# Value quarters in place, merged loads, folded operations, and the inverse lengths of q and k by a power on GpSimd

### Which function is being tuned?

```python
def _layer(x, wqkv, qs, ksc, wo, lg, lb, w1, b1, w2, b2):
    h = shift_token(x)
    q, k, v = jnp.split(h @ wqkv, 3, axis=-1)      # 8 heads of 64
    q = l2norm(q) * qs                             # t / clip(norm(t), 1e-12)
    k = l2norm(k) * ksc
    q, k = rotary_xpos(q, k)
    o = local_attention(q, k, v)
    x = x + o @ wo
    h = shift_token(x)
    h = (h - mean(h)) / sqrt(var(h) + 1e-5) * lg + lb
    a, g = jnp.split(h @ w1 + b1, 2, axis=-1)      # 341 wide each
    return x + (a * gelu(g)) @ w2 + b2
...
x = x + tanh(g_xattn[0]) * _L0_xattn(ctx, _layernorm(x), mask, mask, ...)
x = x + tanh(g_ffn[0]) * _L0_ffn(_layernorm(x), ...)      # _layer twice
x = x + tanh(g_xattn[1]) * _L1_xattn(...)                 # patch depooling
x = x + tanh(g_ffn[1]) * _L1_ffn(...)                     # 8 experts, top 2
x = x + tanh(g_xattn[2]) * _L2_xattn(...)                 # context as keys, values
x = x + tanh(g_ffn[2]) * _L2_ffn(...)                     # ternary weights
x = x + tanh(g_xattn[3]) * _L3_xattn(...)                 # own and context keys
x = x + tanh(g_ffn[3]) * _L3_ffn(...)                     # ternary, convolution, silu
```

### What was edited?

The inverse lengths of q and k move from ScalarE (logarithm, exponential) and the floor on VectorE to GpSimd (maximum, drain, power over 16 columns). The epsilon of the variances comes out of the aggregation of the statistics, through a constant pseudo-group beside them. The value projection is computed as quarters that land on the partitions where attention reads them, so the DMAs between halves are gone; the weights' columns are reordered on the host. The biases of the hidden layer are added by matmuls of bias rows, so the gelu and the gated product take one instruction each. Loads are merged, part of the first ones is issued from ScalarE's queue, the keys and values of the second and third blocks have buffers of their own and are fetched earlier, and the three tables (order, banks, constant matmuls) are new. The constant matmuls number 174 where they were 136.

```diff
 # GpSimd
-                    tile(f"{n}_eps")
-                    tt(rstd[:, s:s + 1], rstd[:, s:s + 1], minus_half[:, 0:1], ALU.pow)
+                    tile(f"{n}_var")
+                    tt(rstd[:, s:s + 1], mv[:, s, 1:2], minus_half[:, 0:1], ALU.pow)
...
-                    yield f"{n}_rot"
-                    for part in (slice(BANK, 2 * BANK), slice(0, BANK)):
-                        n_op = tt(wide_a[:, s, part], wide_a[:, s, part], wide_b[:, s, part], ALU.add)
+                    yield f"{n}_norm"
+                    tile(f"{n}_den")
+                    gp.tensor_scalar(den[:, s, :], den[:, s, :], 1e-24, None, ALU.max)
+                    gp.drain()
+                    tt(rden[:, s, :], den[:, s, :], minus_half[:], ALU.pow).then_inc(*done(f"{n}_norm"))
+                    yield f"{n}_krot"
+                    tt(wide_a[:, s, BANK:], wide_a[:, s, BANK:], wide_b[:, s, BANK:], ALU.add)
+                    yield f"{n}_qrot"
+                    tt(wide_a[:, s, 0:BANK], wide_a[:, s, 0:BANK], wide_b[:, s, 0:BANK], ALU.add)
...
 # ScalarE
-                    yield f"{n}_ln"
-                    a.activation(den[:, s, :], den[:, s, :], ACT.Ln).then_inc(*done(f"{n}_ln"))
-                    yield f"{n}_norm"
-                    a.activation(rden[:, s, :], den[:, s, :], ACT.Exp, scale=-0.5).then_inc(*done(f"{n}_norm"))
...
-                    for c in range(FFC):
-                        n_op = a.activation(wide_b[:, s, c * P:c * P + P], ps(f"{n}_hid", BANK + c * P, P), ACT.Gelu,
-                                            bias=b_1[:, L, 1, c:c + 1])
+                    a.activation(wide_b[:, s, 0:FFC * P], ps(f"{n}_hid", BANK, FFC * P), ACT.Gelu)
...
 # VectorE
-                    yield f"{n}_eps"
-                    ts(rstd[:, s:s + 1], mv[:, s, 1:2], eps, None, ALU.add).then_inc(*done(f"{n}_eps"))
...
-                    yield f"{n}_floor"
-                    ts(den[:, s, :], den[:, s, :], 1e-24, None, ALU.max).then_inc(*done(f"{n}_floor"))
...
-                    for c in range(FFC):
-                        m = stt(wide_a[:, s, part], ps(f"{n}_hid", c * P, P), b_1[:, L, 0, c:c + 1],
-                                wide_b[:, s, part], ALU.add, ALU.mult)
+                    tt(wide_a[:, s, 0:FFC * P], ps(f"{n}_hid", 0, FFC * P), wide_b[:, s, 0:FFC * P], ALU.mult)
...
 # TensorE
-                    m = mm(ps(f"{n}_v"), hs, w_qkv[:, L, 2 * INNER:3 * INNER], start=True, stop=True)
+                    for slot in range(2):
+                        for half in range(2):
+                            b = slot ^ half
+                            m = mm(ps(f"{n}_v", 256 * slot, 256)[64 * half:64 * half + 64, :], hs[:, 64 * b:64 * b + 64],
+                                   w_qkv[:, L, 2 * INNER + 256 * half:2 * INNER + 256 * half + 256], start=True, stop=True)
...
                         for c in range(FFC):
+                            at = BIAS_AT["up"] + ((2 * L + half) * FFC + c) * P
+                            mm(ps(f"{n}_hid", half * BANK + c * P, P), rows[:, at:at + P], row_sel[:], start=True, stop=False)
                             m = mm(ps(f"{n}_hid", half * BANK + c * P, P), w_1[:, L, half, c, :], ht[:, s, :],
-                                   start=True, stop=True)
+                                   start=False, stop=True)
...
 # the queue of SyncE, and ScalarE's first loads
-                yield "third"
-                tile("l2f_bent")
-                tile("pads")
+                yield "keys3"
+                tile("l0f0_y1")
...
+                yield "values3"
+                tile("l2a_sc")
+                sp.dma_start(keep[:, s, 0:2 * BANK], d["v3"][i]).then_inc(signal(f"values3_in{s}"), 16)
...
+            for group in ("source0", "w_first", "source1"):
+                for to, of in LOADS[group]:
+                    act.dma_start(to, of).then_inc(signal(f"{group}_in"), 16)
```

More of the change, by code:

```diff
@@ L98 @@
     "sp": """
-        l0a_dup l0f0_dup l0f1_dup second third store
+        keys3 values3 store
         """.split(),
     "load": """
-        rest0 rest1 rest2 rest3 rest4 rest5 rest6 rest7 rest8 rest9
-        rest10 rest11 rest12 rest13 rest14 kept fetched
+        rest0 rest1 rest2 rest3 rest4 kept fetched rest5 rest6 rest7 rest8 rest9
+        rest10 rest11 rest12 rest13 rest14 rest15 rest16
         """.split(),
@@ L111 @@
     "prep": """
-        biases lens_f search count plug centred steps turn0 turn1 ends clipped0 clipped1 clipped2 clipped3
+        first_rows mask_rows biases lens_f search count plug centred steps turn0 turn1 ends clipped0 clipped1 clipped2 clipped3
         """.split(),
@@ L148 @@
+        30
         """,
     "sp": """
-        ........12....03...130..20132203112302013
+        ...................310012322130
         """,
@@ L220 @@
[L220 to L223, removed]
+ternary_all 6666 1 steps
+l0a_kv 1013 1 l0a_k
+l0a_yt 5422 1 l0a_ht
+l0a_q 1022 1 l0a_qs
+l0a_sc 2466 2 l0a_sub
+l0a_pt 1415 1 l0a_pts
+l0a_pv 2005 2 l0a_o
+l0a_ot 2056 1 l0a_ots
+l0a_out 7442 1 l0a_x
+l0f0_yt 4516 1 l0f0_hs
+l0f0_qk 3400 2 l0f0_turned
+l0f0_v 0737 1 l0f0_vs
+l0f0_qkt 6152 2 l0f0_qts
+l0f0_sc 3554 2 l0f0_sub
+l0f0_pt 3210 1 l0f0_pts
+l0f0_pv 6104 2 l0f0_o
+l0f0_ot 4204 1 l0f0_ots
+l0f0_wo 7211 1 l0f0_y1
@@ new lines @@
+l0f0_sh 0116 1 l0f0_y
+l0f0_lt 4634 1 l0f0_lts
+l0f0_hid 2023 2 l0f0_gated
+l0f0_out 6074 1 l0f0_x
+l0f1_yt 1365 1 l0f1_hs
+l0f1_qk 1054 2 l0f1_turned
+l0f1_v 3630 1 l0f1_vs
+l0f1_qkt 1426 2 l0f1_qts
+l0f1_sc 0464 2 l0f1_sub
+l0f1_pt 3365 1 l0f1_pts
+l0f1_pv 5304 2 l0f1_o
+l0f1_ot 3304 1 l0f1_ots
+l0f1_wo 3304 1 l0f1_y1
+l0f1_sh 0020 1 l0f1_y
+l0f1_lt 1423 1 l0f1_lts
+l0f1_hid 4156 2 l0f1_gated
+l0f1_out 0550 1 l0f1_x
+l1a_yt 4001 1 l1a_ht
+l1a_out 5621 1 l1a_x
+l1f_yt 0421 1 l1f_ht
+l1f_lg 1021 1 l1f_o
@@ new lines @@
+l1f_ot 2045 1 l1f_ots
+l1f_out 3420 1 l1f_x
+l2a_yt 5452 1 l2a_ht
+l2a_sc 1520 2 l2a_sub
+l2a_pt 0200 1 l2a_pts
+l2a_pv 2530 1 l2a_o
+l2f_qt 1150 1 l2f_qts
+l2f_hid 1132 1 l2f_pre
+l2g_qt 6022 1 l2g_qts
+l2g_out 2103 1 l2g_x
+l3a_yt 7200 1 l3a_ht
+l3a_qkv 6044 2 l3a_part l3a_vs
+l3a0_sc 4420 2 l3a0_sub
+l3a1_sc 6200 2 l3a1_sub
+l3a0_pt 3064 2 l3a0_pts
+l3a0_pv 3262 1 l3a0_os
+l3a1_pt 6640 2 l3a1_pts
+l3a1_pv 0233 1 l3a1_os
+l3a_tt 0233 1 l3a_o
+l3a_ot 0233 1 l3a_ots
+l3a_out 0252 1 l3a_x
+l3f_qt 0662 1 l3f_qts
@@ L224 @@
+l3f_hid 2673 1 l3f_act
+l3g_qt 3372 1 l3g_qts
+l3g_out 2070 1 l3f_x
 """
 WARM_TABLE = """
[L229 to L253, removed]
@@ L254 @@
-l3a_yt 0 3 0 0
-l3a_qkv 0 0 0 1
-l3a1_sc 4 2 0 0
-l3a0_pt 0 0 2 0
[L258 to L263, removed]
+l0a_yt 0 4 2 0
+l0a_q 0 1 0 0
+l0a_sc 3 4 0 2
+l0a_pv 0 1 1 0
+l0a_out 1 1 0 0
+l0f0_yt 0 0 0 10
+l0f0_qk 0 0 4 4
+l0f0_v 0 0 0 3
+l0f0_qkt 0 0 2 3
+l0f0_sc 0 0 2 0
+l0f0_pt 0 0 6 0
+l0f0_pv 0 0 3 0
+l0f0_ot 0 0 1 0
+l0f0_sh 0 2 0 0
+l0f1_yt 0 0 3 0
+l0f1_qkt 0 0 1 0
+l0f1_sc 0 0 1 6
+l0f1_pv 2 0 0 0
+l0f1_ot 1 0 0 0
+l0f1_wo 0 1 0 0
@@ L264 @@
+l0f1_sh 0 2 0 0
+l1a_yt 3 0 0 0
+l1f_yt 0 0 0 4
+l1f_out 0 4 6 0
+l2a_yt 3 0 1 3
+l2a_sc 0 0 3 0
+l2a_pv 3 0 0 0
+l2f_qt 3 0 1 14
+l2f_hid 2 0 0 0
+l2g_qt 0 7 0 0
+l2g_out 1 0 0 1
+l3a_yt 0 0 0 4
+l3a0_sc 0 0 2 0
+l3a1_sc 0 9 0 0
+l3a0_pt 0 0 2 0
+l3a0_pv 0 0 1 1
+l3a1_pv 1 2 5 0
+l3a_tt 0 0 1 0
+l3a_ot 0 0 0 2
+l3g_qt 3 0 0 2
+l3g_out 1 2 0 0
 """
@@ L344, in flamingo_stack @@
         plus_round = sb("plus_round", [P, 1])
-        narrow = sb("narrow", [P, sum(WIDTH.values())])
+        head = sb("head", [P, sum(WIDTH.values()) + TILES * D])
         behind = sb("behind", [P, ROW, HELD])
@@ L472, in mask_rows @@
             return rows[:, at:at + ROW]
-        more = slice(1, TILES)
+        near, half_src = sum(WIDTH.values()) + D, 4 * D + CTX
         LOADS = {
-            "xin0": [(xin[:, 0, :], d["x"][0])],
-            "narrow": [(narrow[:], d["narrow"])],
+            "head0": [(head[:, 0:near], d["head"][:, 0:near])],
+            "head1": [(head[:, near:], d["head"][:, near:])],
             "first_bias": [(first_bias[:], d["bias"].rearrange("p j -> (p j)")[0:2 * D].partition_broadcast(3))],
-            "w_src": [(w_src[:], d["w_src"])],
-            "ctx_t0": [(ctx_t[:, 0, :, :], d["ctx_t"][0])],
+            "source0": [(source[:, 0:half_src], d["source"][:, 0:half_src])],
+            "source1": [(source[:, half_src:], d["source"][:, half_src:])],
             "masks": [(mask_row[:], d["mask_f"].partition_broadcast(P))],
-            "xin1": [(xin[:, more, :], d["x"][more].rearrange("i p d -> p i d"))],
             "w_first": [(w_first[:], d["w_first"])],
[L484 to L487, removed]
+            "mask_rows": [(masks_in[32:96:32, :], d["mask_rows"])],
             "bias": [(bias_f[:], d["bias"])],
@@ L544, in load_rest @@
                 for n, group in enumerate(REST):
+                    if n == 5:
+                        yield "kept"
+                        if first("sp", "biases"):
+                            sp.wait_ge(signal("biases", 0), reached("biases", 0))
```

(124 more changed lines are left out.)

368 lines of the change are left out of this document (136 added, 232 removed).

### Where does the old version spend its time?

One profiled execution on the slowest core, in us unless ns is written; L12 is line 12 of the kernel. 1 busy time (PEld: TensorE's weight loads), 2 busy tenths in 40 slices (PEclk: granted clock), 3 DMA queues, 4 the chain that ended last, 5 costly groups with the idle time before them and its releaser, 6 DMA issues.

```text
span 245.6 us, 5608 instructions; the slowest of 8 cores (231.7 to 245.6 us)
## 1 busy us (share of the span) xinstructions
PE 199.3 (81%) x2094; PEld 139.8 (57%) x2094; DVE 182.2 (74%) x563; ACT 131.3 (53%) x279; POOL 87.5 (36%) x162
## 2 busy tenths in 40 slices
PE   0098798875898999965899997898758599799994
PEld 0096577332477997524788885545534357475343
DVE  0746758899865676998667789778997557984874
ACT  2017753573465646844464643255876537684383
POOL 7455152557687310577813123204230010000100
PEclk9999759999799999999799999558999869999999
DMA  4999960010120000012000016100218400000001
GB/s 78 284 298 302 275 212 3 1 21 13 26 34 3 3 0 0 3 42 43 0 5 4 1 59 148 59 1 0 68 40 159 81 0 3 1 3 3 0 3 43
DMA packets 18728, 14.25 MB, mean 58 GB/s; under 512 B 12227, under 2 KB 16010, under 8 KB 18573
## 3 DMA queue, kind: packets, MB, share of 16 engines
q1 hardware_dynamic: 18701, 13.89, 21.8%
HBM read 12.44 MB, written 0.27 MB: 52 GB/s over the span
## 4 chain that ended last, share of the span: by engine, by line
PE 49%; DVE 30%; issue 5%; ACT 5%; DMA 5%; SPq 4%; DVEq 0%; POOL 0%
PE ps_all L1488 7%; PE ps_all L1470 4%; PE ps_all L1630 4%; DVE wide_b L1220 3%; DVE den L1206 3%; PE ps_all L1535 3%; PE ps_all L1523 3%; PE ps_all L1592 3%; PE ps_all L1480 2%; DMA ctx_t<-in_ctx_t 2%; PE ps_all L1612 2%; DMA v_pad<-in_v 2%; PE ps_all L1821 2%; DVE den L1210 2%; PE ps_all L1772 2%
## 5 line engine op out<-in xcount | busy, mean ns | idle before, releaser
L608 POOL TENSOR_TENSOR rstd<-rstd,minus_half 128x1 f32<-128x1 f32 x40 | 22.0, 554 | 64.1 <-DVE rstd L1130 64.0
L1152 DVE TENSOR_REDUCE mx<-ps_all 128x8 f32<-128x512 f32 (+1 forms) x24 | 20.7, 866 | 15.4 <-PE ps_all L1592 5.9
L1470 PE MATMUL ps_all<-still 128*128 128x256 bf16 x136 | 24.0, 288 | 8.3 <-POOLq L621 2.8
L608 POOL TENSOR_TENSOR wide_a<-wide_a,wide_b 128x512 f32<-128x512 f32 x16 | 21.9, 1388 | 17.0 <-DVE wide_b L1220 16.9
L847 ACT COPY wide_a<-ps_all 128x512 f32<-128x512 f32 (+1 forms) x24 | 17.3, 726 | 17.4 <-PE ps_all L1488 11.2
L1470 PEld LDWEIGHTS ps_all<-still 128*128 128x128 bf16 x136 | 12.8, 103 | 19.2 <-issue 4.0
L1488 PE MATMUL ps_all<-ident,wide_b 128*128 128x128 f32 x128 | 19.8, 288 | 0.7 <-ACT wide_b L861 0.3
L847 ACT COPY wide_c<-ps_all 128x128 f32<-128x128 f32 (+2 forms) x24 | 11.8, 495 | 11.0 <-PE ps_all L1790 4.9
L1562 PE MATMUL ps_all<-w_qkv,qt 128*128 128x512 f32 x32 | 15.3, 601 | 1.9 <-ACT qt L869 1.9
L861 ACT ACTIVATE wide_b<-wide_b 128x512 f32<-128x512 f32 (+1 forms) x20 | 14.2, 716 | 4.2 <-DVE wide_b L1155 4.2
L1155 DVE TENSOR_TENSOR wide_b<-ps_all,mx 128x512 f32<-128x512 f32 (+1 forms) x20 | 15.8, 792 | 0.4
(11 more groups left out here) (244 smaller groups left out, 525.5 us busy)
## 6 DMA issues: line engine op xcount, KB each, us to landing
w_qkv<-in_w_qkv SPq DMA_DIRECT2D x2, 768.0 KB, 9.0
w<-in_w SPq DMA_DIRECT2D x3, 384.0 KB, 9.6
raw<-in_tern SPq DMA_DIRECT2D x1, 1024.0 KB, 13.3
wide_c<-wide_c SPq DMA_DIRECT2D x16, 64.0 KB, 2.1
wide_a<-in_k SPq DMA_DIRECT2D x4, 256.0 KB, 2.9
wide_a<-in_k SPq DMA_DIRECT2D x8, 128.0 KB, 4.8
v_pad<-in_v SPq DMA_DIRECT2D x8, 128.0 KB, 5.1
conv_rep<-in_conv_w SPq DMA_DIRECT2D x1, 768.0 KB, 5.2
```

What stands on the lines that cost most here:

```text
L608: return gp.tensor_tensor(o, a, b, op)
L1152: v.tensor_reduce(most, of, AX.X, ALU.max).then_inc(*done(f"{n}_max"))
L1470: mm(ps_all[:, bank, 0:STILL], still[:, 0:P], still[:], start=True, stop=True)
```

### How fast was the old version?

| | before |
|---|---|
| median of 3 runs | 244.37 us (243.2 to 245.71) |
| span of the profiled execution, slowest core | 245.6 us |
| PE busy | 199.3 us (81%), 2094 instructions |
| DVE busy | 182.2 us (74%), 563 |
| ACT busy | 131.3 us (53%), 279 |
| POOL busy | 87.5 us (36%), 162 |
| the chain that ended last | PE 49%, DVE 30%, issue 5%, ACT 5%, DMA 5%, SPq 4% |
| DMA | 14.25 MB, 18728 packets |

### Did it help?

The kernel now needs 4.6% more time.

| | before | after |
|---|---|---|
| median | 244.94 us (4 runs, 243.2 to 245.71) | 256.31 us (4 runs, 255.5 to 262.61) |
| ratio | | 1.046, 95% interval 1.038 to 1.053 |
| span of the profiled execution | 245.6 us | 253.8 us |
| PE busy | 199.3 us | 206.7 us |
| DVE busy | 182.2 us | 178.0 us |

The change makes the kernel 4.6% slower. The page after, its chain by engine: GpSimd, which had 0% of the chain before, now has a fifth of it.

The account below looks back on a forecast made before the run. The prediction saw a four-tile pipeline held back by hand-overs rather than one engine, so removed work counts only in part. It summed 244.4 - 5 - 4 - 3 + 2 + 5 = 239.4, say 239 us, between 230 and 250.

Parts of the forecast that it names:

- it just fits, at a cost in latency that I set at 5 us: GpSimd in both layers: some 80 us of work for eight tiles fits in about 104 us, costing 5 us.
- The price of a power over 16 columns: GpSimd's inverse lengths: 365 ns more per column than an addition, so 6.0 us each, 48 us for eight.
- hold up DVE operations that share its port: Both layers: 6 us powers on GpSimd delay VectorE operations; part of the slower case costing 17 us instead of 5.
- the way to the other side: Both layers: 6 us powers make GpSimd the bound, costing 17 us, ending near 251 us; chance 0.26 slower by over 1%.
- The rest of the change: All but GpSimd's powers: gains of 5, 4 and 3 us, with 2 us charged for added PE work.
- the work taken off VectorE: Epsilon additions, floors and gated-product instructions removed: about 14 us of 182 busy, 5 us of it on the chain.
- the merged first loads: Start of the kernel: with value-half copies by DMA and fewer function tables, 3 us gained.
- the early loads of that block's keys and values: Third-stage keys and values fetched early: the 5.55 us landing wait disappears, counted as 4 us with PE 81% busy.
- The bias matmuls of the hidden layer: PE, hidden layer: 48 matmuls at 229 ns, estimated 5 us; 2 us charged with quartered value products and 38 fillers.

### Why was the prediction wrong?

The forecast was 239 us, 230 to 250, most likely faster; the kernel took 256.3 us against 244.9, 4.6% more.

The main cause of the slowdown is the load that eight powers over 16 columns put on GpSimd in the short stretch of each layer in which the lengths, rotations and scalings of q and k are made. With the powers turned into additions (which leaves the inverse lengths out) and all else of the change kept, the kernel took 238.9 us instead of 256.3. With this part alone put into the kernel before, it took 258.5 us instead of 245.7.

- **The step that failed: "it just fits, at a cost in latency that I set at 5 us".** The prediction spread GpSimd's new work over the 104 us of both layers. But GpSimd has this work in two bursts, and the others wait for its end: 22 us and 18.5 us long before, with 16.7 and 15.5 us of GpSimd already in them. A power with its floor takes some 3.4 us (2.96 + 0.42). Three of them fall into the first stretch and four into the second, so 27 and 29 us of work stand in 22 and 18.5 us, which would lengthen them by 5 and 10.5 us. The stretches grew by 5.4 and 12.3 us (to 27.3 and 30.8 us, GpSimd 95% busy), and the powers cost 17.4 us where 5 were set. Nearly every microsecond then counted: with the powers done twice, 22.8 us more work on GpSimd, the kernel took 23.8 us more; the rotation of k moved to VectorE, 9.5 us less on GpSimd, took 8.6 us less, with the powers untouched.
- **The price of a power over 16 columns was set at 6.0 us, as 16 times the one-column excess.** It is 2.96 us: the first column takes 551 ns, each further one (2959 - 551) / 15 = 161 ns. The two errors worked against each other: the price made the new work twice too large, the spread over 104 us made its effect far too small, and the second was the larger.
- **The powers would also "hold up DVE operations that share its port"**, as part of the way to the other side. VectorE's scaling of k, two inputs in SBUF, took 681 ns on average before and 1,208 ns after. The Trainium skill, "Advanced Engine Details and Errata", section GPSIMD Details, says that the Pool engine shares a read and a write interface with VectorE and conflicts with VectorE's instructions that have two inputs in SBUF. The trace agrees: the four scalings that began while GpSimd did an addition of a rotation took 1.67 to 1.76 us. One that began 0.3 us ahead of a power took 0.68 us, and the power 3.17 instead of 2.93. But with additions in place of the powers the scaling took 1,201 ns on average as well, at 238.9 us in all, and with the powers put into the kernel before it took 699 ns, so the powers by themselves do not lengthen it. It comes mostly with the split of the rotation into a stage for k and one for q: VectorE now starts to scale k while GpSimd still adds q. (With the powers done twice it took 1,526 ns on average: seven of the eight then began behind the start of an addition or of the scaling of q.)
- **The rest of the change was forecast to bring 12 us and to cost 2.** The kernel with the powers turned into additions stands for it: 238.9 us against 245.7 before, 7 us less. The direction held, the size was 3 us too large, and the gain was not where it was looked for: in the kernel with the additions the layers ended no earlier than before (their last matmul began at 150.4 us against 149.1), though they began some 10 us earlier. So neither the work taken off VectorE nor the merged first loads showed at the end of the layers; what held the layers back there was not taken apart. The gain came behind them. In the changed kernel the 5.55 us wait for the landing of the values of the last block (number 3, counted from 0) left the chain, and the time from the layers' last matmul to the end fell by 6.3 us, where 4 were counted for the early loads of that block's keys and values; no run has these loads alone. TensorE was busy for 2.9 of those 5.55 us, not for the 81% that the prediction took from the whole span. The instructions named are gone from VectorE (the gated products fell from 6.9 to 4.4 us), but its busy time fell by only 4.2 us and not 14: the scaling of k grew by 4.2 us, the normalising subtractions of the layers and blocks from 333 to 452 ns each, and its setup work by some 1.5 us.
- **The bias matmuls of the hidden layer** were set at 5 us of work, though 48 at the 229 ns of the row it cites are 11 us; their 48 records show 10.5 us (219 ns each, overlapped), and PE's busy time rose by 7.4 us with them and the 38 more constant matmuls. As the kernel without the powers is faster than before, they were not the cause.
- **The way to the other side was named**: GpSimd as the bound of both layers, 17 us instead of 5, ending near 251 us. That the powers then cost 17.4 us is in part luck, as the 17 went with powers of 6 us each and was not worked out from a stretch. The base under it was some 4 us too low, and its chance of about a quarter was too small for what the busy time by stretch already showed.

The late one-column powers in GpSimd's order were not the cause: with those of the last two tiles ahead of the patch stages, the kernel took 256.8 us. And a return of the lengths to ScalarE gives 245.5 us, no better than before: two more table loads (1,283 ns each), 3.4 us of activations and 4.5 us of floors come back, and the rest of the change brought about as much. That kernel took 6.6 us more than the one with the additions; how these three and the places of the new stages share the 6.6 us was not taken apart.

### What carries over to other kernels?

Before moving work to an engine that is a third busy over the span, read its busy time in the stretch where the work will land, with the bounds of that stretch set by the waits of the others. Add the new work to it: what exceeds the length was here lost nearly one to one, whatever the average said. Take the price of a new shape from an upper bound only together with the room it must fit in; here even half of that price did not fit. When all other engines wait for one, moving a plain addition off it can be worth more than reordering its queue (8.6 us here, against nothing from the one other order).

### What did the runs show of the hardware?

- GpSimd's power of two fp32 tensors: 551 ns over 1 column, 2.93 to 2.96 us over 16, all on 128 partitions; in the same place an addition over 16 columns took 248 ns, and one over 1 column 189. So a power costs some 160 ns per further column, an addition some 4.
- The addition that ends a rotation (128x512, two inputs in SBUF) took 1,266 to 1,415 ns on GpSimd and 682 ns on VectorE. The Trainium skill, "GPSIMD Engine Reference", section Engine selection, puts two-input elementwise work on GpSimd at about twice VectorE's time. The rows agree, at 1.9 to 2.1 times. Moving eight of these additions took 8.6 us off the kernel.
- Of a two-input instruction of VectorE and one of GpSimd that met in these rows, the one that began later was stretched. In the changed kernel GpSimd's addition began at 57.56 us and took its usual 1.26 us, and the scaling of k, begun at 57.61, took 1.76 us instead of 0.68. In the kernel before the scaling began at 60.56 us and took 0.68 us, and the two additions begun at 60.72 took 2.87 us instead of 2.5.
- TensorE's granted clock was lower in the stretches in which TensorE waited longer for GpSimd: 1.00 in both with the additions, 0.88 and 0.89 in the changed kernel, 0.78 and 0.76 with the powers done twice. 1.00 is the upper of its two levels (2.4 GHz); the other figures are means of time at it and at 1.2 GHz. Waits for GpSimd are not all of it: the kernel before had 0.92 and 0.91 there without them. Behind the first stretch, with TensorE itself 98 to 99% busy, it was 0.90 in the changed kernel (77.6 to 106.2 us) and 1.00 before (72.3 to 100.6 us). Part of what a full GpSimd costs may come through that clock; no run separates it.
